# Value blocks gathered by half and completed by ScalarE, with other orders at the start and at the seam to the experts

## The edit

A block of 64 keys is now built from its lower 32 keys, which the gather brings, and its upper 32 keys, which ScalarE copies from the next block's lower half (upper_keys); there is one block more per pass. The weighing of the probabilities waits for these copies. Besides, the first key and query rows and the x loads are issued in another order, the first query projection has a PSUM bank of its own, two more batches are urgent (URGENT 6), the last tile's projection has its own bank and moves up, and the first expert step is always of expert 0 with rows from 0 on, so that its weights and rows need no table. The diff is cut to its core.

```diff
-URGENT, QUICK = 4, 6
+URGENT, QUICK = 6, 6
...
-        VB = sb("VB", [P, 2, 2, QT * NJ, VC])
+        VB = sb("VB", [P, 2, 2, QT * NJ + 1, VC])
...
+        def q_rows(g):
+            return pC[:, :] if g else pS[:, 1, :]
+
+        def projected(t):
+            return pM[:, 0:YW] if t < TILES - 1 else pC[:, 0:YW]
...
+            def first_rows():
+                sp.wait_ge(k_split, 1)
+                sp.wait_ge(km_zero[0], 1)
+                for part, have in enumerate((0, 0, 1)):
+                    r = MR + part * GL * HD
+                    sp.dma_start(KM[r:r + HD, 0, 0, :, WINDOW:WINDOW + P], k_nat[0:GH * HD, 0, have, 0:P]).then_inc(km_first, 16)
+                sp.wait_ge(q_split, 1)
+                for part, have in enumerate((0, 1, 0)):
+                    r = MR + part * GL * HD
+                    sp.dma_start(Q4[r:r + GL * HD, 0, :, 0:P], q_nat[:, 0, have, 0:P]).then_inc(q4_first, 16)
...
-                    p, m, r = g % 2, h * QT * NJ // 2, h * QS // 2
+                    p, m = g % 2, h * (QT * NJ // 2 + 1)
+                    n = QT * NJ // 2 + 1 - h
                     reach(sp, vwin_out[p][h], 16 * (g // 2 + 1))
                     reach(sp, pv_full, 2 * QT * (g - 1))
                     for b in range(2):
-                        sp.dma_start(VB[64 * b:64 * b + 64, p, b, m:m + QT * NJ // 2, :],
-                                     view(vwin[p, r:r + 2 * WINDOW, b * VC:(b + 1) * VC], [[WINDOW * 2 * VC, QT * NJ // 2], [1, VC]])).then_inc(vb_in[p][h], 16)
+                        sp.dma_start(VB[64 * b:64 * b + WINDOW, p, b, m:m + n, :],
+                                     view(vwin[p, m * WINDOW:(m + 1) * WINDOW, b * VC:(b + 1) * VC], [[WINDOW * 2 * VC, n], [1, VC]])).then_inc(vb_in[p][h], 16)
...
-            spread_k(0)
-            spread_q(0)
+            first_rows()
             sp.wait_ge(vpad_out, 32)
             sp.wait_ge(vb_zero, 1)
             spread_v(0, 0)
+            spread_k(0)
+            spread_q(0)
+            gather_v(0, 0)
+            load_x(0)
             load_x(1)
-            gather_v(0, 0)
             spread_v(0, 1)
             gather_v(0, 1)
+            load_x(2)
             for g in range(QUADS):
                 spread_k(g + 1)
                 if g:
                     gather_v(g, 1)
                 spread_q(g + 1)
                 spread_v(g + 1, 0)
-                load_x(g + 2)
                 gather_v(g + 1, 0)
                 spread_v(g + 1, 1)
...
+                load_x(g + 3)
...
+            sp.wait_ge(scores_full, 2 * TILES)
+            sp.dma_start(wbuf32[:, 0, :], wall_words[:, 0, :]).then_inc(wb_in[0], 16)
...
-            load_weights(0)
-            load_weights(1)
             for n in range(BODY):
                 sp.wait_ge(rows_out[n], 2 * 16 * CHUNKS)
             sp.wait_ge(pads_out, 16 * NE)
             sp.wait_ge(tail_out, 16)
-            for s in range(3):
+            sp.dma_start(xg[:, 0, :, :], xs[0:NT, :].rearrange("(n p) c -> p n c", p=P)).then_inc(xg_in[0], 16)
+            sp.wait_ge(table_done, 1)
+            load_weights(1)
+            for s in range(1, 3):
                 load_rows(s)
...
+            def upper_keys(g, h):
+                if 0 <= g < QUADS:
+                    p, m = g % 2, h * QT * NJ // 2
+                    act.wait_ge(vb_in[p][h], 32 * (g // 2 + 1))
+                    reach(act, pv_full, 2 * QT * (g - 1))
+                    for b in range(2):
+                        nc.scalar.copy(VB[64 * b + WINDOW:64 * b + 64, p, b, m:m + QT * NJ // 2, :],
+                                       VB[64 * b:64 * b + WINDOW, p, b, m + 1:m + QT * NJ // 2 + 1, :]).then_inc(vb_whole, 1)
...
                 exps(s, 1)
+                if s % QT == 0:
+                    upper_keys(s // QT, 0)
+                if s % QT == 2:
+                    upper_keys(s // QT, 1)
                 split_high(s)
...
+                if s == TILES + 1:
+                    residual(TILES - 1)
+                    spread(TILES - 1)
+                    moments(TILES - 1)
...
+                        if s == TILES:
+                            inverse(TILES - 1)
+                            normalise(TILES - 1)
+                            turn(TILES - 1)
...
-                    reach(pe, k_split, g + 1)
-                    nc.tensor.matmul(pC[:, :], Wq[:, :], x_at, start=True, stop=True).then_inc(q_full, 1)
+                    if g:
+                        reach(pe, k_split, g + 1)
+                    nc.tensor.matmul(q_rows(g), Wq[:, :], x_at, start=True, stop=True).then_inc(q_full, 1)
...
-                    reach(pe, vb_in[g % 2][t % QT // 2], 32 * (g // 2 + 1))
+                    if t % 2 == 0 and a == 0:
+                        pe.wait_ge(vb_whole, 4 * g + 2 * (t % QT // 2) + 2)
```

More of the change, by code:

```diff
@@ L242, in build @@
         pM = ctx.enter_context(nc.psum_tensor("pM", [P, 512], FP32))
-        m_out = pM[:, 0:YW]
         m_rank = [pM[:, n:n + 8 * NE] for n in (256, 256 + 8 * NE)]
@@ L286, in build @@
         vb_in = [[sem(f"vb_in_{p}_{h}") for h in range(2)] for p in range(2)]
+        vb_whole = sem("vb_whole")
         scores_full = sem("scores_full")
@@ L395, in _, with load_turned @@
         def _(sp):
-            def load_x(g):
+            def load_turned(g):
                 if 0 <= g < QUADS:
@@ L399, in load_x @@
                     sp.dma_start(xT[:, g % 3, :], xT_in_dram[:, g * QS:(g + 1) * QS]).then_inc(xT_in[g % 3], 16)
+            def load_x(g):
+                if g > 1:
+                    load_turned(g)
+                if 0 <= g < QUADS:
                     sp.dma_start(Y[:, g * QT:(g + 1) * QT, 0:D], xt_dram[:, g * QT:(g + 1) * QT, :]).then_inc(y_in[g % 3], 16)
@@ L405, in _ @@
                 sp.dma_start(w[:, :], d.rearrange("(a b) -> a b", b=1)).then_inc(proj_in, 16)
-            load_x(0)
+            load_turned(0)
             sp.dma_start(ident[:, :], c_ident).then_inc(consts_in, 16)
@@ L415, in _ @@
             sp.dma_start(bo_row[:, :], bo.rearrange("(a b) -> a b", a=1)).then_inc(consts_in, 16)
+            load_turned(1)
+            def first_rows():
[8 more added lines that the diff above has]
+                    sp.dma_start(Q4[r:r + GL * HD, 0, :, 0:P], q_nat[:, 0, have, 0:P]).then_inc(q4_first, 16)
             def spread_k(g):
@@ L421, in spread_k @@
                     reach(sp, scores_full, 2 * QT * (g - 1))
[L422 to L425, removed]
                     c = 0 if g else P
@@ L436, in spread_q @@
                     reach(sp, scores_full, 2 * QT * (g - 1))
[L437 to L440, removed]
                     c = 0 if g else P
@@ L495, in _ @@
                     sp.dma_start(xs[NE * REGION:NE * REGION + NT, :].rearrange("(n p) c -> p n c", p=P), padrow[:, :, :]).then_inc(tail_out, 16)
+            sp.wait_ge(b1_in, 16)
+            sp.wait_ge(w_lo, 2 * NE)
+            sp.wait_ge(b2_done, 3)
+            sp.wait_ge(scores_full, 2 * TILES)
+            sp.dma_start(wbuf32[:, 0, :], wall_words[:, 0, :]).then_inc(wb_in[0], 16)
             sp.wait_ge(pad_done, 1)
@@ L500, in _ @@
                 sp.dma_start(xs[bass.ds(row, NT), :].rearrange("(n p) c -> p n c", p=P), padrow[:, :, :]).then_inc(pads_out, 16)
[L501 to L504, removed]
             def load_rows(s):
@@ L594, in dispatch, with roots @@
                                                  Y[:, t, 0:ROW], None).then_inc(rows_out[t % BODY], 16)
-            def roots(s):
+            def roots(s, hurry):
                 for k in range(len(BATCHES)):
-                    if ready(k) == s:
+                    if ready(k) == s and urgent(k) == hurry:
                         root_of(k)
             for s in range(LAST):
-                if not live(s):
-                    roots(s)
+                roots(s, True)
                 for k, (t0, size) in enumerate(BATCHES):
@@ L607, in _ @@
                             dispatch(t0 + n, k, s)
-                if live(s):
-                    roots(s)
+                roots(s, False)
             def scatter(j):
@@ L669, in split_of @@
                     reach(act, q4_in[p], 16 * 3 * (g // 2))
-                    nc.scalar.activation(q_nat[:, p, 0, :], pC[:, :], ACT.Identity, bias=qb[:, :]).then_inc(q_hi, 1)
+                    nc.scalar.activation(q_nat[:, p, 0, :], q_rows(g), ACT.Identity, bias=qb[:, :]).then_inc(q_hi, 1)
                 else:
@@ L724, in _ @@
                 split_of(s)
-                if s == FIRST:
+                if s == FIRST + 1:
                     spread_k_upper()
-                if s == FIRST + 1:
+                if s == FIRST + 2:
                     spread_k_rest()
                 exps(s, 1)
+                if s % QT == 0:
+                    upper_keys(s // QT, 0)
+                if s % QT == 2:
+                    upper_keys(s // QT, 1)
                 split_high(s)
@@ L844, in residual @@
                     reach(dve, proj_full, t + 1)
```

(67 more changed lines are left out.)

## The computation

```python
# x: (32, 256, 128) fp32; 16 heads of 8; window 32; 8 experts of 128 -> 512 -> 128, the best 2 per token
q, k, v = (heads(x @ W + b) for W, b in ((Wq, bq), (Wk, bk), (Wv, bv)))
scores = einsum('bhqd,bhkd->bhqk', q, k) / sqrt(8)
allowed = (j <= i) & (i - j < 32)
attn = softmax(where(allowed, scores, -1e30))
x = layernorm(x + join(einsum('bhqk,bhkd->bhqd', attn, v)) @ Wo + bo)
top_w, top_idx = top_k(x @ gate_w, 2); top_w = softmax(top_w)
combine[t, top_idx] += top_w
h = gelu(einsum('td,edf->tef', x, w1) + b1)
y = einsum('tef,efd->ted', h, w2) + b2
out = layernorm(x + einsum('ted,te->td', y, combine))
```

## Where the time went without the edit

| | |
|---|---|
| profiled execution | 663.87 us, span 662.0 us |
| PE busy | 571.6 us (86%) |
| DVE busy | 474.5 us (72%) |
| ACT busy | 391.5 us (59%) |
| POOL busy | 348.3 us (53%) |
| PE, tenths in 40 slices | 3889899999898799997874299999999999993995 |
| DMA, tenths in 40 slices | 4767979668877778677611678887878788835693 |
| DMA packets | 126817, of which 46865 under 512 B |
| VB<-vwin | 64 issues of 144.0 KB |

### Its profile

One profiled execution on the slowest core, in us unless ns is written; L12 is line 12 of the kernel. 1 busy time (PEld: TensorE's weight loads), 2 busy tenths in 40 slices (PEclk: granted clock), 3 DMA queues, 4 the chain that ended last, 5 costly groups with the idle time before them and its releaser, 6 DMA issues.

```text
span 662.0 us, 26343 instructions
## 1 busy us (share of the span) xinstructions
PE 571.6 (86%) x10193; PEld 422.7 (64%) x10193; DVE 474.5 (72%) x1462; ACT 391.5 (59%) x918; POOL 348.3 (53%) x354
## 2 busy tenths in 40 slices
PE   3889899999898799997874299999999999993995
PEld 1556566555565566664553199999999999981331
DVE  7455686666677478887777488888888888862664
ACT  3455566555575466664541177777776777751576
POOL 9200115335353254476557247676766666773674
PEclk9999999898899799999976599999999999996998
DMA  4767979668877778677611678887878788835693
GB/s 99 127 132 147 141 129 151 152 166 158 155 117 152 145 149 158 151 180 165 142 40 42 210 263 278 272 279 272 273 265 278 262 284 273 273 123 193 195 276 98
DMA packets 126817, 121.90 MB, mean 184 GB/s; under 512 B 46865, under 2 KB 105300, under 8 KB 126694
## 3 DMA queue, kind: packets, MB, share of 16 engines
q1 hardware_dynamic: 116374, 102.28, 59.9%
q0 software_dynamic: 8640, 17.06, 9.5%
q10 hardware_dynamic: 1680, 0.87, 0.6%
HBM read 40.68 MB, written 28.12 MB: 104 GB/s over the span
## 4 chain that ended last, share of the span: by engine, by line
PE 46%; POOL 14%; issue 13%; DMA 11%; SPq 9%; DVE 6%; ACT 1%; POOLq 0%; ACTq 0%; DVEq 0%
PE pO L1276 8%; PE pT L1167 6%; DMA VB<-vwin 5%; PE pO L1185 5%; POOL xs L593 4%; POOL zs L619 4%; PE pS L1262 4%; PE pT L1262 4%; SPq L430 4%; PE pS L1157 4%; PE pS L1173 2%; POOL area L628 2%; PE pC L1118 2%; PE pC L1108 2%; POOL area L634 2%
## 5 line engine op out<-in xcount | busy, mean ns | idle before, releaser
L593 POOL DMA_INDIRECT xs<-Y,pos x128 | 125.3, 979 | 152.6 <-PE pS L1157 112.4
L619 POOL DMA_INDIRECT zs<-E,dst x142 | 151.6, 1068 | 80.3 <-DVE dst L1064 31.5
L697 ACT COPY PT<-pT 128x512 f32<-128x512 f32 x128 | 75.0, 586 | 88.3 <-PE pT L1167 86.4
L1276 PE MATMUL pO<-area 128*128 128x128 f16 x1704 | 110.6, 219 | 0.0
L1276 PEld LDWEIGHTS pO<-area 128*128 128x128 f16 x1704 | 101.1, 98 | 0.8
L851 DVE TENSOR_REDUCE nmax<-pS 128x8 bf16<-128x512 f32 x128 | 87.2, 683 | 13.9 <-PE pS L1157 13.5
L1167 PE MATMUL pT<-ident,E 128*128 128x128 f32 x512 | 88.6, 297 | 2.4 <-issue 2.2
L1185 PEld LDWEIGHTS pO<-VB,PT 128*32 128x32 f32 x4096 | 47.8, 115 | 65.7 <-issue 57.4
L1059 DVE SCALAR_TENSOR_TENSOR area<-VB,area 128x1024 f16<-128x1024 f32 x71 | 87.0, 1225 | 2.4
L703 ACT ACTIVATE E<-pS 128x512 f32<-128x512 f32 x128 | 76.9, 602 | 7.4 <-PE pS L1173 7.4
L1185 PE MATMUL pO<-VB,PT 128*32 128x18 f32 x4096 | 61.1, 190 | 14.0 <-issue 7.0
(11 more groups left out here) (182 smaller groups left out, 1006.1 us busy)
## 6 DMA issues: line engine op xcount, KB each, us to landing
area<-wall SPq DMA_DIRECT2D x71, 546.0 KB
E<-xs SPq DMA_DIRECT2D x71, 132.0 KB
VB<-vwin SPq DMA_DIRECT2D x64, 144.0 KB
area<-zs SPq DMA_DIRECT2D x16, 512.0 KB, 4.5
area<-k_nat SPq DMA_DIRECT2D x90, 64.0 KB
Q<-q_nat SPq DMA_DIRECT2D x45, 128.0 KB
vwin<-v_nat SPq DMA_DIRECT2D x32, 144.0 KB
xT<-xT_in_dram SPq DMA_DIRECT2D x16, 256.0 KB, 6.4
```

Of the source, the lines that this page charges most:

```text
L593: nc.gpsimd.indirect_dma_start(xs, bass.IndirectOffsetOnAxis(ap=pos[:, c, t:t + 1], axis=0), Y[:, t, 0:ROW], None).then_inc(rows_out[t % B ...
L619: nc.gpsimd.indirect_dma_start(zs, bass.IndirectOffsetOnAxis(ap=dst[:, u, n:n + 1], axis=0), zrow[:, v, n, :], None, bounds_check=TOPK * T ...
L697: nc.scalar.copy(PT[:, t % 2, a, :, :].rearrange("p j q -> p (j q)"), pT[:, a, :]).then_inc(probsT_done, 1)
L1276: last = nc.tensor.matmul(o, hp[:, v, c, n * P:(n + 1) * P], wts2[:, part, c, :], start=False, stop=(c == FC - 1 and part == 0 and hp is Hl))
```

## Forecast, written ahead of the run

TensorE was taken to set the pace in attention, leaving only its waits to win. From 664.4 us, less 3 (value blocks), 2.5 (start) and 4 (seam), came 654.9, say 655 us; 8 times in 10 between 648 and 662.

## On the chip

Slower: a run takes 2.0% more time than it did.

The changed kernel takes 677.87 us (median of 10 runs, 673.2 to 686.84), against 664.39 us for the kernel before (10 runs, 660.12 to 665.0): ratio 1.0203, 95% interval 1.0167 to 1.024. It is slower, and the time lies above the predicted range of 648 to 662 us. A second set of runs gave 1.0245 (1.017 to 1.0321). The first profile caught a slow execution of 684.68 us, so the rows here are from the second profile of the same kernel, an execution of 677.83 us.

The account below looks back on a forecast made before the run.

Parts of the forecast that it names:

- The value blocks: Attention stage: halved value gathers land earlier and save half of TensorE's 6.2 us wait for them, 3 us gained net.
- are due only some matmuls later: Attention stage: copies of the probabilities, pushed back by part of each 1.3 us, are needed later, so little was counted.
- The copies' own size: ScalarE, attention stage: two 576-column copies per half pass, about 0.65 us each, 42 us over the kernel.
- The way to slower: Attention: ScalarE waits for a pass's second gather, holds back exponentials, exposes half of 42 us: 679 us; slower chance 0.08.
- full gains at both ends: Kernel start and seam to the experts: about 2.5 us and about 4 us gained, also counted in the 679 us case.
- The start: Kernel start: query projection no longer waits for the key split and its first rows go out first, about 2.5 us gained.
- The seam to the experts: Attention to experts: GpSimd's backlog empties earlier, last projection moves up, first weights and rows need no table, about 4 us gained.

## Review

### Why the prediction was wrong

**The main cause.** The second value gather of each pass was issued behind the key transfers of the next pass and landed after ScalarE had reached the copies that need it. ScalarE then waited 19.9 us in 12 waits (2.9 us at most), and the weight split and the copies of the probabilities waited behind it, so that TensorE stood 29.4 us for these copies where it had stood 0.5 us before. The 14 passes from the second to the last key projection took 305.25 us instead of 283.68: +21.6 us, where the two profiled spans differ by +13.9 us; other parts gave back the rest. With nothing changed but the gather issued ahead of the key transfers, the same kernel with the same copies took 648.17 us (0.9801 of the kernel before), against 677.87 us (1.0203) for the change.

**The value blocks (predicted: 3 us gained).** This is the step that failed. The prediction said that the copies push the copies of the probabilities back, that these "are due only some matmuls later", and so counted little. That ScalarE had idled 0.85 us on average in its 99 waits ahead of the copies of the probabilities says nothing about the one place per pass where a gather must land first. Two numbers of the traces show it: the gather in the kernel before landed just in time for its product (6 waits of 6.2 us in all mean no reserve), and the change puts two copies of 0.67 us, a weight split of 1.2 us and the first copy of the probabilities, 0.6 us, between landing and product, 3.1 us in a row. The gather's landing became shorter by less: in the chain of waits a second gather took 5.5 to 8.0 us before (five of them) and 4.6 to 7.2 us after (thirteen).

In sizes: the first of the 14 passes is told under the start. The other 13 took 280.73 us instead of 264.48, 16.3 us lost, and 255.76 us with the value blocks alone put back as they were and all else of the change kept (an execution of 651.89 us). With nothing altered in the change but the gather issued first they took 251.60 us. A pass at TensorE's full clock took 20.5 us in the change and 18.8 with the gather first, close to the 1.60 us that ScalarE waited in one such pass. Over the 13 passes TensorE was idle for 16.2 us more in the change than with the gather first, and busy for 13.0 us more with the same matmuls, at a granted clock (the share of the full clock that it got) of 0.94 instead of 0.99. The mean clock differed likewise in every run: 0.908 to 0.938 in the change, 0.948 to 0.958 with the gather first. By what way the order of the gather changed the clock was not shown.

**The copies' own size (predicted 0.65 us each and 42 us; measured 0.670 and 42.8) was right**, and their work by itself was not the cause: with the gather first the same 42.8 us of ScalarE went into a kernel 2% faster than before. The Trainium skill, "ScalarE: Activation LUTs", section "What ACT_TABLE_LOAD costs", gives 186 ns and 0.833 ns per column for an activation on a 128-partition tile without pointer operands; an estimate from that for 576 and for 8 columns is 666 and 193 ns, and the copies of 32 partitions measured 670 and 204 ns.

**The way to slower was named, and underrated.** The prediction had ScalarE, in order, standing at the wait for the second gather of a pass, at 679 us, but gave slower a chance of 0.08. The measured median lies within 2 us of that, in part by luck, as the price was half the copies' work, counted on top of full gains at both ends, and neither held. The copies do not cost half their work wherever they stand: with the gather first no such cost showed. While the gather is late their length does count: with copies of 8 columns instead of 576, ScalarE still waited 19.2 us, yet the kernel took 657.85 us; the shorter copies explain 13 us of the 17.8 us by which its 14 passes were shorter than in the change, and the rest is open. The Trainium skill, "TensorE: Matmul & The Clock Gate", section "Architectural detail: the array is 16× 32×32, not 1× 128×128", calls ScalarE's queue strict FIFO. The trace agrees: in a pass where ScalarE waited 1.60 us for the gather, until 119.73 us, nothing of its program ran meanwhile, though the first transposes that its next copy of the probabilities reads were done at 119.12.

**The start (predicted 2.5 us) gained, but did not keep it.** The first scores began at 17.92 us instead of 21.03, 3.1 us earlier. The third key projection, one pass on, began at 44.26 us instead of 42.49, 1.8 us later. In that pass TensorE stood 3.0 us for the query rows of the next pass (1.8 before) and 2.3 us ahead of the second tile's scores, for what the profile does not show, and the granted clock was 0.85 of the full one instead of 1.00. With the value blocks put back as they were this projection began at 45.91 us, so the other orders at the start have a part in it; which of them was not isolated.

**The seam to the experts (predicted 4 us) failed.** The last scatter still started 5.8 us after the last positions began to be written (381.04 - 375.23, before 368.10 - 362.29), so moving up the last tile's projection and the two more urgent batches left GpSimd's queue there as long as it was. In the timeline of the changed kernel (start us, us, instruction):

```profile
375.23 0.19 DVE L991 TENSOR_REDUCE pos<-picked 128x4 uint32<-128x32 f32 x1
...
381.04 0.96 POOL L615 DMA_INDIRECT xs<-Y,pos  x1 [0.30 <-issue]
...
385.86 0.39 SPq L544 DMA_DIRECT2D E<-xs  x1
...
388.26 3.09 SPq L532 DMA_DIRECT2D E<-xs  x3
```

With a fixed address for the first rows, their load went out 4.82 us after the last scatter started, 5.49 before: 0.7 us. But the weights of the second step now stand between the first and the second row load, 2.4 us apart. The third transposes of rows, behind which the first expert matmuls stand, began 16.83 us after the last positions, 15.98 before. What did gain, and had not been predicted, is the end of the attention stage: 40.96 us instead of 46.28 from the last key projection to the last product with the values. It is not the value blocks, as with these put back it was 39.2 us; which of the other parts did it was not isolated.

### What to carry to other kernels

When work is put between a transfer's landing and its use, compare the landing with the new use in the one pass where it comes last, and follow the loop back to what releases the transfer; an average of idle times hides it. A small wait for a transfer, as the 6.2 us here, can mean that there is no reserve; it does not bound what more delay can cost. ScalarE's wait for a transfer held up everything behind it in its program, so issue the transfer earlier (here: ahead of transfers that wait for the next pass) before giving the engine more to do. And follow a gain past the place where it was meant to arise: the 3.1 us of the start were gone one pass later.

### What was not expected of the hardware

ScalarE copied 32 partitions of 576 columns to the 32 partitions above them in 0.667 to 0.674 us, about the same rate per column as other copies of this trace (0.587 us for 128 partitions of 512 columns). Halving the second gather's bytes (72 instead of 144 KB, to 32 instead of 64 partitions) shortened its landing only from about 6.4 to about 5.5 us (middle values of those in the chain), with six key transfers ahead of it in both kernels.
